# Shared-expert down products issued unit by unit in an attention and mixture-of-experts kernel

**Profile.** How to read it: one execution, slowest core, us unless ns; L and a number is a source line. 1 busy time by engine, 2 the same in 40 slices (tenths; PEclk the granted TensorE clock), 3 DMA queues, 4 the chain that set the end, 5 groups by cost and what they waited for, 6 DMA issues and landing times.

```text
span 344.7 us, 7889 instructions
## 1 busy us (share of the span) xinstructions
PE 313.0 (91%) x2018; PEld 256.5 (74%) x2019; DVE 205.4 (60%) x745; ACT 158.0 (46%) x321; POOL 153.0 (44%) x179
## 2 busy tenths in 40 slices
PE   1989889999999989698896999999999999999994
PEld 1667767787787768577675888888888888888884
DVE  5457687667566684548642555555555555456556
ACT  1685777377553644523221544444443544452220
POOL 6100217375555757667000156656656666660000
PEclk9999999999999999899999999999999999999999
DMA  7912231011101101113100132232223232107934
GB/s 206 307 32 61 69 110 54 18 46 34 46 26 39 41 31 48 33 53 108 35 0 17 46 95 78 77 84 84 83 73 89 77 84 73 46 11 209 299 104 122
DMA packets 36773, 27.14 MB, mean 79 GB/s; under 512 B 4354, under 2 KB 33412, under 8 KB 36752
## 3 DMA queue, kind: packets, MB, share of 16 engines
q1 hardware_dynamic: 32400, 18.40, 19.9%
q0 software_dynamic: 4352, 8.47, 7.4%
HBM read 15.23 MB, written 12.14 MB: 79 GB/s over the span
## 4 chain that ended last, share of the span: by engine, by line
PE 76%; DVE 15%; issue 3%; ACT 3%; POOL 1%; DMA 1%; DVEq 0%
PE ps L888 10%; PE ps L1104 9%; PE ps L890 8%; PE ps L889 8%; PE ps L952 7%; PE ps L1029 7%; PE ps L925 5%; PE ps L1092 5%; PE ps L939 4%; PE ps L1072 3%; PE ps L907 2%; PE ps L971 2%; ACT prob L429 2%; DVE nmax L585 2%; PE ps L911 1%
## 5 line engine op out<-in xcount | busy, mean ns | idle before, releaser
L385 POOL DMA_INDIRECT ybuf<-yrow,yid x72 | 70.9, 985 | 75.5 <-DVE yrow L818 61.9
L364 POOL DMA_INDIRECT xbuf<-xrow,pos x64 | 63.1, 986 | 21.2 <-issue 18.0
L807 DVE TENSOR_TENSOR ehid<-esil,ps 128x512 f32<-128x512 f32 x36 | 24.8, 688 | 38.4 <-ACT esil L534 38.4
L534 ACT ACTIVATE esil<-ps 128x512 f32<-128x512 f32 x36 | 21.5, 597 | 44.9 <-PE ps L890 44.9
L501 ACT ACTIVATE sil<-ps 128x512 f32<-128x512 f32 x32 | 19.0, 597 | 48.4 <-PE ps L890 48.4
L952 PE MATMUL ps<-v_sb,pT 128*128 128x129 f32 x288 | 38.6, 279 | 0.0
L1104 PE MATMUL ps<-w_dn,ehT 128*128 x288 | 38.1, 275 | 0.0
L429 ACT ACTIVATE prob<-ps,nmax 128x128 f32<-128x128 f32 (+7 forms) x32 | 23.7, 740 | 29.1 <-DVE nmax L585 29.0
L925 PE MATMUL ps<-xT,yT 128*128 128x512 f32 (+3 forms) x96 | 36.2, 487 | 0.0
L952 PEld LDWEIGHTS ps<-v_sb,pT 128*128 128x128 f32 x288 | 34.8, 192 | 0.5 <-ACT pT L438 0.2
L1104 PEld LDWEIGHTS ps<-w_dn,ehT 128*128 128x128 f32 x288 | 35.1, 192 | 0.1
(11 more groups left out here) (135 smaller groups left out, 600.1 us busy)
## 6 DMA issues: line engine op xcount, KB each, us to landing
xg<-xbuf SPq DMA_DIRECT2D x72, 65.0 KB, 1.8
raw<-wall SPq DMA_DIRECT2D x10, 256.0 KB, 2.7
xrow<-ybuf SPq DMA_DIRECT2D x8, 256.0 KB, 5.2
out<-x_all SPq DMA_DIRECT2D x8, 256.0 KB, 2.3
x_all<-x SPq DMA_DIRECT2D x3, 512.0 KB, 6.9
w_dn<-wall SPq DMA_DIRECT2D x1, 1280.0 KB, 8.4
ybuf<-yrow,yid POOLq DMA_INDIRECT x72, 2.3
xbuf<-padrow SPq DMA_DIRECT2D x16, 65.0 KB, 2.8
```

Source lines behind the costliest of these rows:

```text
L364: pl.indirect_dma_start(out=xbuf, out_offset=bass.IndirectOffsetOnAxis(ap=pos[:, g, n:n + 1], axis=0), in_=xrow[k][b % 2][:, tile, :], in_ ...
L385: pl.indirect_dma_start(out=ybuf, out_offset=bass.IndirectOffsetOnAxis(ap=yid[par][:, k:k + 1], axis=0), in_=yrow[par][:, k, :], in_offset ...
L807: ve.tensor_tensor(slots(ehid[par][:]), slots(esil[par][:]), halves(pair_banks(par), 1), ALU.mult).then_inc(S["emul"], 1)
```

**Old kernel.**

| | before |
|---|---|
| time, median of 3 (lowest to highest) | 348.24 us (346.54 to 348.41) |
| the profiled execution: its time, its span | 346.43 us, 344.7 us |
| granted TensorE clock, mean | 0.995 |
| TensorE busy | 313.0 us (91%) |
| VectorE busy | 205.4 us (60%) |
| ScalarE busy | 158.0 us (46%) |
| GpSimd busy | 153.0 us (44%) |
| chain that ended last, TensorE's share | 76% |

**Computes.**

```python
def _ffn(x, w1, w2, w3):
    return jax.nn.silu(x @ w1.T) * (x @ w3.T) @ w2.T
...
    shared = jnp.zeros_like(xf)
    for i in range(sw1.shape[0]):                    # 2 shared experts, hidden size 256
        shared = shared + _ffn(xf, sw1[i], sw2[i], sw3[i])
    logits = xf @ router_w.T + expert_bias
    rw, sel = jax.lax.top_k(logits, TOPK)            # 2 of 8
    rw = jax.nn.softmax(rw.astype(jnp.float32), axis=-1).astype(x.dtype)
    ...
        acc = acc + cw[:, None] * _ffn(xf, e1, e2, e3)
...
    x = x + _L0_attn_ref(_layernorm(x, axis=-1), L0_attn_Wk, L0_attn_Wq, L0_attn_Wv)
    x = x + _L0_ffn_ref(_layernorm(x, axis=-1), L0_ffn_router_w, L0_ffn_expert_bias, ...)
```

**Change tried.**

`down` takes a unit instead of a group and is issued one unit at a time, two units behind `up`; it still accumulates in one bank over the group. The PSUM banks are assigned anew (odd units 0 and 5, the last of them before the routed experts 6 and 7; down products of odd groups bank 1). On VectorE and ScalarE, multiplies, silus, residual adds, router steps and the splitting of x into high and low parts are put in another order. The transposes of the first routed rows are issued around the last two down units of group 3, and the wait for that group's residual add moves behind the first two routed up products. In the last groups, the additions of the returned routed rows are spread one per unit.

```diff
         def unit_banks(n):
-            return (2, 3) if n % 2 == 0 else (0, 1)
+
+            return (2, 3) if n % 2 == 0 else (6, 7) if n == 4 * NB - 1 else (0, 5)
 
         def down_bank(g):
-            return 4 if g % 2 == 0 else 6
+            return 4 if g % 2 == 0 else 1
...
             add_attn(NA - 2)
-            x2_rest(1)
             top_two(NG - 2)
+            mul(0, 0)
             add_attn(NA - 1)
             aggr_2(NG - 1)
+            mul(0, 1)
             positions(NG - 2)
-            mul(0, 0)
             norm_2(NG - 1)
-            mul(0, 1)
             mul(0, 2)
-            top_two(NG - 1)
+            x2_rest(1)
             mul(0, 3)
             mul(1, 0)
+            top_two(NG - 1)
+            add_shared(0)
+            mul(1, 1)
+            x2_rest(2)
+            mul(1, 2)
             positions(NG - 1)
-            mul(1, 1)
...
             x_rest(0, 1)
+            add_shared(NB - 1)
+            x2_rest(NB)
             e_mul(0, 0)
...
             for g in range(NB + 1, NG):
-                mul(g, 0)
-                mul(g, 1)
-                add_shared(g - 1)
-                if g + 1 < NG:
-                    x2_rest(g + 1)
-                add_y(2 * (g - NB - 1))
-                mul(g, 2)
-                mul(g, 3)
-                add_y(2 * (g - NB - 1) + 1)
-            for n in range(2 * (NG - NB - 1), NG):
-                add_y(n)
+                for u in range(4):
+                    mul(g, u)
+                    if u == 1:
+                        add_shared(g - 1)
+                        if g + 1 < NG:
+                            x2_rest(g + 1)
+                    elif u or g > NB + 1:
+                        add_y(rows)
+                        rows += 1
...
-            def down(g):
-                after(pe, "mul", 4 * g + 3)
-                after(pe, "addb", g - 2)
+            def down(n):
+
+                g, u = n // 4, n % 4
+                after(pe, "mul", n)
+                if u == 0:
+                    after(pe, "addb", g - 2)
+                c = u % 2 * C
                 for t in range(GT):
-                    for u in range(4):
-                        c = u % 2 * C
-                        last = pe.matmul(bank(down_bank(g), C, t * C), hs[g % 2][u][:, t * P:(t + 1) * P],
-                                         w_dn[:, u // 2, c:c + C], start=u == 0, stop=u == 3)
-                last.then_inc(S["dn"], 1)
+                    last = pe.matmul(bank(down_bank(g), C, t * C), hs[g % 2][u][:, t * P:(t + 1) * P],
+                                     w_dn[:, u // 2, c:c + C], start=u == 0 and t == 0, stop=u == 3 and t == GT - 1)
+                if u == 3:
+                    last.then_inc(S["dn"], 1)
...
             up(0, 2)
+            down(0)
+            up(0, 3)
+            down(1)
             t2(NG - 1)
-            up(0, 3)
+            up(1, 0)
+            down(2)
             logits(NG - 1)
-            up(1, 0)
             up(1, 1)
+            down(3)
+            up(1, 2)
+            down(4)
             ranks(NG - 1)
-            down(0)
-            up(1, 2)
             up(1, 3)
-            after(pe, "x2", NA - 1)
-            for g in range(2, NB):
-                up(g, 0)
-                up(g, 1)
-                down(g - 1)
-                up(g, 2)
-                up(g, 3)
-            down(NB - 1)
+            down(5)
+            for n in range(8, 4 * NB):
+                up(n // 4, n % 4)
+                down(n - 2)
...
             pe.wait_ge(S["tab"], 1)
-            after(pe, "addb", NB - 1)
             x_transpose(0, 0)
+            down(4 * NB - 2)
+            down(4 * NB - 1)
+            word = step_word(0)
             x_transpose(0, 1)
-            word = step_word(0)
             e_up(0, 0, word)
             x_transpose(0, 2)
             e_up(0, 1, word)
+            after(pe, "addb", NB - 1)
             h_transpose(0, 0)
...
-            pe.wait_ge(S["eyout"], done(2 * L + 1))
-            for g in range(NB + 1, NG):
-                up(g, 0)
-                up(g, 1)
-                down(g - 1)
-                up(g, 2)
-                up(g, 3)
-            down(NG - 1)
+            down(4 * NB + 1)
+            for n in range(4 * NB + 4, 4 * NG):
+                up(n // 4, n % 4)
+                down(n - 2)
+            down(4 * NG - 2)
+            down(4 * NG - 1)
```

More of the change, by code:

```diff
@@ L504, in _ @@
             weights(NG - 2)
-            silu(0, 0)
-            silu(0, 1)
+            for u in range(4):
+                silu(0, u)
             row_copy(NG - 1)
-            silu(0, 2)
             t2_out(NG - 1)
-            silu(0, 3)
             silu(1, 0)
-            weights(NG - 1)
             silu(1, 1)
@@ L515, in _ @@
             silu(1, 2)
+            weights(NG - 1)
             silu(1, 3)
@@ L519, in _ @@
                 silu(g, 1)
-                x2_high(g + 1)
+                if g + 1 < NB:
+                    x2_high(g + 1)
                 silu(g, 2)
                 silu(g, 3)
+            x2_high(NB)
             def x_out(i, off):
@@ L553, in _ @@
             h_out(PAIRS // 2 - 1, 0)
+            silu(NB, 0)
             h_out(PAIRS // 2 - 1, 1)
+            silu(NB, 1)
             for g in range(NB, NG):
-                silu(g, 0)
-                silu(g, 1)
+                if g > NB:
+                    silu(g, 0)
+                    silu(g, 1)
                 if g + 1 < NG:
@@ L754, in _ @@
             add_attn(NA - 2)
-            x2_rest(1)
             top_two(NG - 2)
+            mul(0, 0)
             add_attn(NA - 1)
             aggr_2(NG - 1)
+            mul(0, 1)
             positions(NG - 2)
-            mul(0, 0)
             norm_2(NG - 1)
-            mul(0, 1)
             mul(0, 2)
-            top_two(NG - 1)
+            x2_rest(1)
             mul(0, 3)
             mul(1, 0)
+            top_two(NG - 1)
[3 more added lines that the diff above has]
+            mul(1, 2)
             positions(NG - 1)
-            mul(1, 1)
             after(ve, "rt2", NG - 1)
             ve.tensor_copy(padpos[:], count[0:1, NG, :]).then_inc(S["padpos"], 1)
-            add_shared(0)
-            x2_rest(2)
-            mul(1, 2)
+            mul(1, 3)
             expert_ends()
-            mul(1, 3)
-            slot_rows()
             for g in range(2, NB):
                 mul(g, 0)
+                if g == 2:
+                    slot_rows()
                 mul(g, 1)
                 add_shared(g - 1)
-                x2_rest(g + 1)
+                if g + 1 < NB:
+                    x2_rest(g + 1)
+                mul(g, 2)
                 if g == 2:
                     step_table()
-                mul(g, 2)
                 mul(g, 3)
-            add_shared(NB - 1)
             def row_meta(i, off):
@@ L863, in _ @@
             x2_rest(NB + 1)
-            for u in range(2, 4):
-                mul(NB, u)
+            mul(NB, 2)
+            mul(NB, 3)
+            rows = 0
             for g in range(NB + 1, NG):
-                mul(g, 0)
-                mul(g, 1)
-                add_shared(g - 1)
-                if g + 1 < NG:
-                    x2_rest(g + 1)
-                add_y(2 * (g - NB - 1))
-                mul(g, 2)
-                mul(g, 3)
-                add_y(2 * (g - NB - 1) + 1)
-            for n in range(2 * (NG - NB - 1), NG):
-                add_y(n)
+                for u in range(4):
+                    mul(g, u)
+                    if u == 1:
+                        add_shared(g - 1)
+                        if g + 1 < NG:
+                            x2_rest(g + 1)
+                    elif u or g > NB + 1:
+                        add_y(rows)
+                        rows += 1
             add_shared(NG - 1)
@@ L1021, in up @@
                     product(bank(bk), part(xs, c, 0), part(xs, c, 1), x2h[g % 2][:], x2l[g % 2][:]).then_inc(S["gu"], 1)
-            def down(g):
-                after(pe, "mul", 4 * g + 3)
-                after(pe, "addb", g - 2)
-                for t in range(GT):
-                    for u in range(4):
-                        c = u % 2 * C
-                        last = pe.matmul(bank(down_bank(g), C, t * C), hs[g % 2][u][:, t * P:(t + 1) * P],
-                                         w_dn[:, u // 2, c:c + C], start=u == 0, stop=u == 3)
-                last.then_inc(S["dn"], 1)
+            def down(n):
[4 more added lines that the diff above has]
+                c = u % 2 * C
+                for t in range(GT):
+                    last = pe.matmul(bank(down_bank(g), C, t * C), hs[g % 2][u][:, t * P:(t + 1) * P],
+                                     w_dn[:, u // 2, c:c + C], start=u == 0 and t == 0, stop=u == 3 and t == GT - 1)
+                if u == 3:
+                    last.then_inc(S["dn"], 1)
             logits(NG - 2)
             p_transpose(NA - 1)
-            pe.wait_ge(s_w, 16)
             after(pe, "wlo", NX - 1)
@@ L1038, in _ @@
```

(40 more changed lines are left out.)

**Predicted.** Where the change acts, TensorE was taken as the bound, its short waits as what can be won: 8.5 + 1.2 + 1.0 - 1.9 = 8.8 us, 348.2 - 8.8 = 339.4 us, range 336.0 to 343.5.

**Effect.** Faster: a run takes 3.6% less time than it did.

| | before | after |
|---|---|---|
| time, median of the runs (lowest to highest) | 347.40 us (346.54 to 348.41, 4 runs) | 334.69 us (334.14 to 336.30, 4 runs) |
| ratio, 95% interval | | 0.9644 (0.9616 to 0.9671) |
| profiled execution: time, span | 346.43, 344.7 us | 334.63, 332.8 us |
| TensorE busy | 313.0 us (91%) | 309.8 us (93%) |
| VectorE busy | 205.4 us (60%) | 206.2 us (62%) |

The kernel is 3.6% faster. The forecast was 339.4 us with a range of 336.0 to 343.5: the direction was right, the gain was larger than the range allowed. It started from 348.24 us, the median of three runs of the kernel before; with a fourth run that median is 347.40 us.

The account below looks back on a forecast made before the run.

Parts of the forecast that it names:

- Waits for a multiply vanish when a down unit stands between up products: Shared experts: a down product needs a unit two back, about 0.9 us of work, so these waits should nearly all go.
- The size of a wait: TensorE's listed idle time where the change acts: 8.5 of 9.5 us counted as gained.
- 24 more switches between the two kinds of product at 0.08 us, 1.9 us lost: First up matmul after a down product holds the next back 0.31 us, following step 0.23; 24 more switches cost 1.9 us.
- The longest wait, 2.3 us, cut by the earlier multiply, and 1.2 us of clock back: Unit 0's multiply moves ahead of the second last softmax add; without the wait, granted clock 0.79 over 6 us returns 1.2 us.
- The split of the first routed rows hides about 1 us: Under the last two down products: about 1 us more of issue and of ScalarE's and VectorE's round trip hidden.
- The later router costs nothing: Last routing steps come perhaps 1 us later, but gathered rows were loaded long before first use: no cost.
- new wait of some 2 us that was feared at the first routed rows: Rival: routing or gather chain wait there, plus 0.4 us per switch in 24 places, gives about 350 us; slower 0.03.
- The missing clock term: Behind the longest wait: granted clock averages 0.79 over 6 us; without that wait 1.2 us was counted back.

**Why the prediction was right in direction and too small in size.**

The kernel went from 347.4 to 334.7 us because TensorE, which bounds the shared experts, no longer waits there except once at their start: 8.5 us of the 11.9 us of span came between attention and the first routed up product, 2.7 us in the last four groups. The parts of the change need each other. With the down products issued by group again and the rest kept, the kernel took 339.2 us; with feeding by unit but VectorE's and ScalarE's old orders it took 347.5 us, no better than before; with those and TensorE's router steps early again, 340.7 us.

**Waits for a multiply vanish when a down unit stands between up products: right, but not by itself.** The prediction counted on the down unit, about 0.9 us of work, that now always stands between two up products. Where the engines have nothing else to do, in the last groups, that held: 37.6 us became 34.9, and it stayed 34.9 to 35.0 in every kernel fed by unit, in the old orders too (but there 2.0 us were lost again behind the last down product, as VectorE still had returned rows to add). In groups 0 and 1 the router's steps share VectorE's queue. With the old orders the top-two search stood ahead of a multiply and waited 7.2 us for logits that TensorE now issues some 4 us later; one down unit and one up product, 2.3 us together, do not cover that.

**The size of a wait: too small; this term was mis-sized.** The prediction took the idle time that the profile lists, 9.5 us in the rows it used, and counted 8.5 of it as gained, and 1.0 us more for the first routed rows. The waits that really went are partly others: 6.7 us listed between the start of the third up unit and the first routed up product, and 1.85 us in the last groups, 8.6 us in ten waits. But each costs more than is listed. In the kernel before:

```profile
316.12 0.40 PE L890 MATMUL ps<-x2h,w_parts 128*128 128x512 f32 x1
317.01 0.50 PE L888 MATMUL ps<-x2h,w_parts 128*128 128x512 f32 x1 [0.50 <-DVE pT L714]
317.35 0.40 PE L889 MATMUL ps<-x2l,w_parts 128*128 128x512 f32 x1
```

The step from the first start to the second is 0.89 us instead of 0.235, as the listed wait begins at the modelled end of a pipelined matmul, and the following step is 0.34 us instead of 0.235. So 0.50 listed cost 0.76. The other six waits for a multiply, measured alike, cost 0.26 to 0.28 us more than is listed, the three at the first routed rows 0.2 to 0.3 us more. Ten times 0.26 is 2.6 us, and 8.6 + 2.6 = 11.2 us is what the two stages gained (8.5 + 2.7).

**24 more switches between the two kinds of product at 0.08 us, 1.9 us lost: this step failed.** The up block behind a down unit does lose 0.08 us, but the down block wins it back: 8 of its matmuls take 0.81 us, a quarter of a block of 32 takes 0.87 (3.49 / 4). In the trace the weight load of the first down matmul starts beside the last up matmul (160.91 and 160.90 us). A kernel with ten switches fewer, two units at a time, took 334.9 us, the same, and two units of each kind 4.59 us, twice the 2.30 us of one and one. There are also 20 more switches, not 24, as in group 3 and in group 7 the last three down units stand together. The Trainium skill, page "TensorE: Matmul & The Clock Gate", section "Step-by-step: what each phase is for", says that the next weights load while the current matmul runs; the trace agrees with those two starts. I had priced one side of a switch only.

**The longest wait, 2.3 us, cut by the earlier multiply, and 1.2 us of clock back: this step failed too.** The wait stayed at 2.23 us and the clock behind it low. VectorE's order no longer kept it, as its first multiply now stood idle 1.86 us for the silu. ScalarE kept it: Tanh of the router weights, which waited 3.62 us for the router, and then a table load of 1.28 us stood ahead of the first silu. With that silu put first the wait was 0.29 us, the granted clock 1.00 from 138 to 145 us (0.76 after the change), and the kernel took 332.0 us. The Trainium skill, page "ScalarE: Activation LUTs", section "What ACT_TABLE_LOAD costs", gives 1283 ns for a load; the trace agrees with 1.28 us. The section counts a drain of 1380 ns on top; here Tanh ended at 137.14 us and the silu started at 138.46, so the whole switch took 1.32 us.

**The split of the first routed rows hides about 1 us: right in kind, far too small.** With the split undone and the residual add of group 3 ahead of the routed rows again, the kernel took 339.2 us, 4.6 us more. In the profiled executions 3.2 us of that are waits ahead of the first routed up product and 0.2 us lie in the loop, though the clock was low at its start; the rest is not traced.

**The later router costs nothing: right.** It came later than the 1 us that was expected: the first gathered rows were requested 3.2 us later (168.7 instead of 165.5 us). They still stood ready at the first transpose at 175.8 us. Of the new wait of some 2 us that was feared at the first routed rows, 0.6 us came.

In the prediction's terms: 11.2 us for the waits instead of 8.5 + 1.0, nothing for the clock instead of 1.2, nothing for the switches instead of -1.9; 1.0 us ahead of the third up unit (the top-two search runs earlier, and a listed wait of 0.54 us for it is gone), and -0.4 us in the loop, where a wait of 0.6 us is new. That sums to 11.8 of 11.9 us of span. Of the 4.7 us between the forecast and the measured time, another 0.8 us is the kernel before, whose median was 348.2 us with three runs and 347.4 with four. The missing clock term pulled the other way and hid part of the miss: with the first silu put first, so that the longest wait and the low clock went as forecast, the kernel was at 332.0 us, still farther from 339.4.

**What to carry to other kernels.**

A wait in a queue of matmuls costs more than the profile lists: take it from the starts of the matmuls around it, and add what follows it. Where the orders of several engines are rearranged together, one part alone may win nothing (here TensorE's, without VectorE's and ScalarE's), since an in-order engine that waits for a late side task holds every product behind it; keep the side task's producer and consumer in step: with TensorE's router steps early again the same old orders took 340.7 us. Before a wait is put down to the engine that the row names, look one engine further back for a table load or a small function standing ahead of the one that counts.

**What the runs showed of the hardware.**

- The clock was at half behind short idle times. After the change, TensorE idled 2.23 us and then ran 141 to 144 us at a granted clock of 0.50, that is 1.2 instead of 2.4 GHz, with matmul starts 0.43 us apart instead of 0.235. Three waits of 0.78, 1.02 and 0.72 us close together were followed by 0.57 over 4 us in the kernel without the split; but before the change three of 0.83, 1.02 and 0.63 us at the same place were followed by 1.00. What decides between the two was not tried. Nor did it follow in every execution: the kernel with two units at a time, profiled with the same wait of 2.23 us and the low clock behind it, had a mean granted clock of 1.000 in two of its six executions, where one spell of 3 us at half takes 0.005 off the mean.
- The attention part, the same in all kernels, has such a spell in some executions: from 25 to 60 us the granted clock was 0.95 in four of the profiled ones and 1.00 in the other four, about 1.75 us (0.05 x 35). It accounts for most of the spread in where the third up unit starts, 139.9 to 142.1 us, and may account for the spread of 2 us among a kernel's runs. After the change the run of 336.30 us had a mean granted clock of 0.989, the other three, 334.14 to 334.75 us, 0.994 to 0.995; where in a run the clock was low is known for the profiled ones alone.
- After the table load for silu, Tanh ran without another (148.66 us before the change, and 139.07 us with the first silu put first), and it had needed none beside the softmax's exp: the whole trace has two loads, at 0.99 us and at 138.12 us. The order of functions of different kinds can so be chosen to put the one load where ScalarE is idle.
